# Projection copies moved from VectorE to ScalarE, and K weights prepared ahead of V weights in the first block

### What does this kernel compute?

```python
q, k, v = (proj(wq), proj(wk), proj(wv))          # 16 heads of 128
q = (q @ fq1_w.T + fq1_b) * (q @ fq2_w.T + fq2_b)
k = (k @ fk1_w.T + fk1_b) * (k @ fk2_w.T + fk2_b)
...
kv = jnp.cumsum(jnp.einsum('bhncd,bhnce->bhnde', kc, vc), axis=2)
o = inter + intra                                  # causal, in chunks of 64
x = _layernorm(x + rmsnorm(o) @ wo.T)
x = _layernorm(x + (silu(xq @ sign(W_g).T) * (xq @ sign(W_u).T)) @ sign(W_d).T)
```

### Which lines change?

The copies of the projections from PSUM (K and Q heads in `proj_evac`, V in `v_chains`) go to ScalarE instead of VectorE. In the loop over heads, block 0 now prepares the K weights of heads 0 and 1 ahead of the first V weights, as the other blocks did already; for these the order stays as it was.

```diff
         def proj_evac(h):
...
-                p.op(DV, lambda e, half=half, r2=r2, b=2 * r2 + half: e.tensor_copy(
+                p.op(AC, lambda e, half=half, r2=r2, b=2 * r2 + half: e.copy(
                     kqf[r2][:, half * 512:(half + 1) * 512], PS[b][:, :]),
                     reads=[psb[2 * r2 + half]], writes=[kqf_b[r2]])
...
-                p.op(DV, lambda e, tt=tt, js=js, bank=bank: e.tensor_copy(
+                p.op(AC, lambda e, tt=tt, js=js, bank=bank: e.copy(
                     vtm_v[:, tt, js * 512:(js + 1) * 512], PS[bank][:, :]),
                     reads=[psb[bank]], writes=[vtm_t[tt]])
...
-            if blk > 0:
-                proj_prep(W["wk"], 0, cache=wkT_hbm, cached=True)
-                proj_prep(W["wk"], 1, cache=wkT_hbm, cached=True)
-                v_prep(0, cached=True)
+            proj_prep(W["wk"], 0, cache=wkT_hbm, cached=(blk > 0))
+            proj_prep(W["wk"], 1, cache=wkT_hbm, cached=(blk > 0))
             for h in range(H):
-                if h % 4 == 0 and (blk == 0 or h > 0):
+                if h % 4 == 0:
                     v_prep(h // 4, cached=(blk > 0))
-                if blk == 0 and h == 0:
-                    proj_prep(W["wk"], 0, cache=wkT_hbm, cached=False)
-                    proj_prep(W["wk"], 1, cache=wkT_hbm, cached=False)
                 proj_head(W["wk"], h)
                 if h + 2 < H:
                     proj_prep(W["wk"], h + 2, cache=wkT_hbm, cached=(blk > 0))
                 proj_evac(h)
```

### Where does the old version spend its time?

How to read it: one execution, slowest core, us unless ns; L and a number is a source line. 1 busy time by engine, 2 the same in 40 slices (tenths; PEclk the granted TensorE clock), 3 DMA queues, 4 the chain that set the end, 5 groups by cost and what they waited for, 6 DMA issues and landing times.

```text
span 4610.9 us, 36762 instructions; the slowest of 8 cores (4537.9 to 4610.9 us)
## 1 busy us (share of the span) xinstructions
PE 2835.2 (61%) x12480; PEld 1247.4 (27%) x12480; DVE 1060.2 (23%) x2090; ACT 701.6 (15%) x995; POOL 172.2 (4%) x269
## 2 busy tenths in 40 slices
PE   0656467827864878732451047879696869686950
PEld 0222223313331333311120023334242324232420
DVE  0111311222231212354125621111111111201124
ACT  0000000000000001244001222222222222122210
POOL 0000000000000000000000000000000000000000
PEclk9988688968986989855775578989897989898985
DMA  6666521071135114311651168586767686677543
GB/s 99 135 146 138 109 74 46 33 146 46 37 86 106 48 53 78 60 19 24 127 101 54 55 115 143 103 139 95 131 93 127 84 134 108 112 102 117 101 91 118
DMA packets 768151, 430.50 MB, mean 93 GB/s; under 512 B 707552, under 2 KB 707552, under 8 KB 762848
## 3 DMA queue, kind: packets, MB, share of 16 engines
q0 software_dynamic: 57504, 201.48, 23.8%
q1 hardware_dynamic: 701824, 176.34, 22.1%
q10 hardware_dynamic: 8640, 50.34, 3.1%
HBM read 369.36 MB, written 33.55 MB: 87 GB/s over the span
## 4 chain that ended last, share of the span: by engine, by line
PE 41%; DMA 40%; DVE 8%; issue 5%; ACT 4%; SPq 2%; DVEq 0%; POOL 0%; ACTq 0%; POOLq 0%
PE ps L290 12%; PE ps L749 11%; DMA wdT<-wdsg 11%; PE ps L341 10%; DMA ringg<-sgn 5%; PE ps L793 5%; DMA ringu<-sgn 3%; DMA wTh<-wkT_hbm 3%; DMA xres<-xkv 2%; DMA xrow<-xkv 2%; DMA xbf<-xrow 2%; SPq L200 2%; DMA wvT<-wrow 1%; DMA wrow<-wk 1%; DMA wrow<-wo 1%
## 5 line engine op out<-in xcount | busy, mean ns | idle before, releaser
L290 PE MATMUL ps<-xbf,wTh 128*128 128x512 bf16 x2560 | 631.0, 409 | 360.7 <-DMA wTh<-wrow 225.8
L793 PE MATMUL ps<-wdT,pgr 128*128 128x512 bf16 x2048 | 490.0, 405 | 294.8 <-DMA wdT<-wdsg 294.8
L749 PE MATMUL ps<-xq_fm,ringg 128*128 128x512 bf16 x2048 | 473.2, 385 | 297.8 <-DMA ringg<-sgn 297.8
L749 PE MATMUL ps<-xq_fm,ringu 128*128 128x512 bf16 x2048 | 477.5, 388 | 41.9 <-DMA ringu<-sgn 41.9
L290 PEld LDWEIGHTS ps<-xbf,wTh 128*128 128x128 bf16 x2560 | 265.9, 104 | 707.4 <-issue 456.2
L341 PE MATMUL ps<-wvT,xbf 128*128 128x512 bf16 x2048 | 454.4, 385 | 0.0
L793 PEld LDWEIGHTS ps<-wdT,pgr 128*128 128x128 bf16 x2048 | 208.9, 103 | 575.9 <-issue 365.5
L749 PEld LDWEIGHTS ps<-xq_fm,ringg 128*128 128x128 bf16 x2048 | 202.4, 99 | 548.9 <-issue 314.8
L314 ACT ACTIVATE t1s<-ps,c_bk 128x512 f32<-128x512 f32 x128 | 87.9, 687 | 1522.5 <-DMA wTh<-wkT_hbm 1044.4
L300 DVE CAST kqf<-ps 128x512 bf16<-128x512 f32 x160 | 110.7, 692 | 851.9 <-PE ps L290 851.9
L758 DVE TENSOR_TENSOR pgr<-ps,gsb 128x512 bf16<-128x512 f32 x128 | 88.5, 692 | 922.5 <-PE ps L749 901.1
(11 more groups left out here) (96 smaller groups left out, 1326.7 us busy)
## 6 DMA issues: line engine op xcount, KB each, us to landing
wrow<-wg POOLq DMA_DIRECT2D x32, 1024.0 KB, 10.2
wrow<-wu POOLq DMA_DIRECT2D x32, 1024.0 KB, 8.9
wds<-wd POOLq DMA_DIRECT2D x64, 512.0 KB, 5.9
wTh<-wkT_hbm ACTq DMA_DIRECT2D x48, 512.0 KB, 3.3
wvT<-wvT_hbm ACTq DMA_DIRECT2D x12, 2048.0 KB, 7.8
xrow<-xkv POOLq DMA_DIRECT2D x16, 1024.0 KB, 8.1
wrow<-wv POOLq DMA_DIRECT2D x8, 1024.0 KB, 8.6
wvT_hbm<-wvT POOLq DMA_DIRECT2D x4, 2048.0 KB, 8.1
```

The lines of the kernel that those rows point to most:

```text
L290: fns = [lambda e, dt=dt, bank=bank, half=half, wTv=wTv: e.matmul(PS[bank][:, :], wTv[:, dt, :], xbf_v[:, dt, half * 512:(half + 1) * 512] ...
L749: fns = [lambda e, dt=dt, half=half, bank=bank, rv=rv: e.matmul(PS[bank][:, :], rv[:, dt, :], xq_v[:, dt, half * 512:(half + 1) * 512], st ...
L793: fns = [lambda e, rt=rt, tt=tt, bank=bank, wdT_v=wdT_v: e.matmul(PS[bank][:, :], pgr_v[:, rt, tt * 128:(tt + 1) * 128], wdT_v[:, rt, :], ...
```

### How long did it take before?

| what | value |
|---|---|
| median of 3 runs | 4622.74 us (4613.08 to 4774.5) |
| the profiled execution's own time | 4612.62 us |
| its span, slowest core (core 6) | 4610.9 us |
| TensorE matmuls, busy | 2835.2 us (61%) |
| VectorE, busy | 1060.2 us (23%) |
| ScalarE, busy | 701.6 us (15%) |
| granted clock of TensorE, mean, core 6 | 0.816 |

### What was predicted before the run?

TensorE was taken to set the K pass's end, its stalls set by ScalarE's queue. 55 + 15 + 13 + 6 - 5 = 84 us onto about 4618 us gave 4700 us, 1.7% slower, range 4660 to 4735 us.

### Did it help?

Slower: a run takes 0.92% more time than it did.

| what | before | after |
|---|---|---|
| median of 28 runs each, side by side | 4615.06 us (4585.78 to 4841.81) | 4658.69 us (4632.01 to 4893.3) |
| ratio | | 1.0092, 95% interval 1.007 to 1.0114 |
| span of the profiled execution, slowest core | 4610.9 us | 4640.5 us |
| mean span of its eight cores | 4570.2 us | 4616.6 us |
| start of the last Q projection matmul, mean of eight cores | 1918.4 us | 1980.5 us |

The kernel became 0.92% slower, about 42 us. Executions in which one die showed a lower granted clock stand in the medians and ranges of the table but not in the ratios and stage times, so of the profile of experiment E1, which is one, only cores 4 to 7 are used. The spans of the two slowest cores alone differ by only 30 us, since the slowest core of the profile before was an outlier of its own; the means over cores differ by 46 us.

The account below looks back on a forecast made before the run.

Parts of the forecast that it names:

- The main cause: K pass, cached blocks: both copies stand in ScalarE's queue between the landed load and t1s, 55 us in series.
- The step that failed first: 1.4 us a head: K pass, cached blocks: two copies at 687 ns lengthen each of 39 waits by 1.4 us, 55 us in all.
- The clock: K pass: a longer stall costs TensorE clock, an estimated 0.4 us a head, 39 times, 15 us.
- Heads without a load in the queue: Q pass, block 0, last heads of a block: one half's copy ahead of t1s, 0.45 us for some 30 heads, 13 us.
- V copies: The last V copy delays the next V load by 0.7 us nine times, 6 us.
- The relief of VectorE: VectorE's copies leaving it bring nothing, since nothing waits for it.
- The step that failed second: the order of block 0: Block 0: heads 0 and 1 run under the V load, third K load still queues behind it; credited 5 us.
- the largest term: K pass, cached blocks: two copies a head ahead of t1s, 39 x 1.4 = 55 us.

Follow-up runs that it names:

- E1: The changed kernel with each head's K or Q copies placed behind the feature map of the head before, still on ScalarE; 1.0009 of the kernel before (0.9969 to 1.0048).

### Why was the prediction right in direction and wrong in size?

**The main cause, as forecast.** The change made the kernel 0.92% slower (ratio 1.0092, interval 1.007 to 1.0114), because the copies of the K and Q projections now stand in ScalarE's queue between the landing of the next head's weights and t1s, the activation that the feature-map matmuls wait for. In the cached blocks (1 to 3) TensorE's stall grew from 4.1 us to 5.1 us per head, 39 times, and the Q pass, which follows them, ended 62 us later. Moving the same copies behind t1s, still on ScalarE, brought the pass back to within 3 us of the old end and the time to 1.0009 of before (0.9969 to 1.0048); that kernel keeps the new order of block 0, which alone measured 0.9981 (0.9954 to 1.0009). The kernel before with the K and Q copies alone on ScalarE reproduced the delay, 65 us. The Trainium skill, "PSUM — Partial Sum Buffer", section "Engine vs sequencer instructions", says that ScalarE's queue is strictly first in, first out. The trace agrees: in one head on core 6 the matmul that t1s reads was through near 705.0 us, the weights landed at 708.06 us, and t1s started only at 709.28 us, behind both copies; that is 1.22 us after the landing, against 0.25 us in a head of the kernel before.

**The step that failed first: 1.4 us a head.** The prediction charged two copies at 687 ns, the time of t1s on the same shape, 1.4 us a head and 55 us in all. The trace shows 0.97 us more in that head, and 1.0 us as the mean, 39 x 1.0 = 39 us. A ScalarE copy takes 586 ns, and the second starts right behind the first: from the start of the first to the start of t1s are 1.15 us (708.13 to 709.28 us). Beside this, the 0.25 us between the landing and t1s became 0.07 us between the landing and the first copy: 0.07 + 1.15 = 1.22 us. Why ScalarE starts sooner there was not tested. The row for a better guess was on the page before: the Silu out of PSUM on 128x512, an activation without a bias tile, took 594 ns, while t1s, 687 ns, reads its bias from one.

```profile
L755 ACT ACTIVATE gsb<-ps 128x512 f32<-128x512 f32 x128 | 76.0, 594 | 841.4 <-PE ps L749 841.4
```

The Trainium skill, "ScalarE: Activation LUTs", section "What ACT_TABLE_LOAD costs", gives 186 ns plus 0.833 ns an element for an activation with immediate scale and bias, which makes an estimate of 613 ns for 512 elements, and about 93 ns more for each per-partition operand. The trace agrees in the step, 687 - 594 = 93 ns, and measures the Silu 19 ns and the copy 27 ns shorter than the estimate.

**Terms that held.** The clock: estimated at 15 us, measured as 13.6 us more for the same K, V, Q and feature-map matmuls (mean of six cores), with a granted clock of 0.50 (1.2 GHz) at the start of a head behind a stall and 1.00 (2.4 GHz) at its end. The clock fell behind the shorter stall of before as well; only the longer stretch at the lower level is new (in one head of each kernel, 0.50 from 701.9 to 704.9 us before and from 711.4 to 715.4 us after). Heads without a load in the queue: predicted 0.45 us for 30, 13 us; the stall went from 0.74 to 0.98 us, 0.24 us for 40, about 10 us. V copies: predicted 6 us; with these alone on ScalarE the ratio was 1.0027 (1.0001 to 1.0054) and the Q pass ended 4.7 us later, no more than the 5.6 us between two kernels whose passes are the same. The relief of VectorE, 199 us of work, brought next to nothing, as forecast: TensorE's waits for the products on VectorE shrank by 3 us. The waits, 39 + 10 - 3 = 46 us, and the 14 us of slower matmuls make 60 of the 62 us at the end of the pass.

**The step that failed second: the order of block 0 and where it pays.** The prediction credited 5 us in block 0 itself. There it gave nothing: with the order alone the first V chain started at 188.2 us instead of 188.5 us. The two heads that are loaded earlier are held up by the third K load, which is now issued right behind the store of the V weights and takes 13.5 to 14.5 us, against 8.6 to 10.5 us before. What came with it lies some 2,170 us later, in the output projection, where the prediction put no change; no row before could tell it: the last load of output-projection weights takes 9.8 to 11.3 us instead of 18 to 28 us. In all three kernels with the new order every core shows the short load, in all five with the old order every core shows the long one, whichever engine does the copies. The stage from the first output-projection matmul to the first feed-forward matmul is 13 to 15 us shorter for it. The kernels' times do not show this clear of noise: the order alone measured 0.9981 of before (0.9954 to 1.0009), and all copies on ScalarE with the old order 1.0107 (1.0072 to 1.0142) beside 1.0092.

**The sum.** Predicted 84 us and 4700 us; measured 62 us at the end of the Q pass, 15 us given back in the output projection, 46 us left in the mean over cores and about 42 us in the slowest core's time. The forecast was slower, and it was; the median fell just outside the range, 1.3 us below its lower end of 4660 us, because the largest term was 16 us too large and the output projection, which no edit touches, gave back 15 us that stood nowhere in the sum.

**What stays open.** Why the order acts on that load. Three things go together in every trace. Where the load is long (all cores of the five kernels with the old order), the transpose that runs beside it is issued 0.17 to 0.22 us ahead of it and takes 16.0 to 26.6 us, and a packet of the instruction queue (q14) moves between 0.5 us ahead of the load's start and 3.5 us behind it. Where the load is short (all cores of the three kernels with the new order), the transpose is issued 0.46 to 0.48 us ahead and takes 6.6 to 8.1 us, and that packet moves 7.5 to 11.5 us behind the start. This is coincidence in the traces, without an exception, and not a cause that was tested: filling a tile on GpSimd ahead of the load, in the old order, left the lead at 0.2 us, the packet where it was and the load at 18.6 to 24.6 us.

### What carries over to other kernels?

Before work is moved to an engine because it is idle, look at what that engine's queue holds: if it issues loads and stands until they land, everything behind the load is serial with it, and moved work is paid wherever it stands ahead of the next thing that another engine waits for (here 0.97 us of the 1.15 us of two copies). Program order within the queue is the cheap cure: with the same copies behind t1s, the activation that the next matmuls wait for, the kernel measured 1.0009 of before instead of 1.0092. Size moved work by a row of the same engine with the same kinds of operands, not only the same shape.

### What did the runs show of the hardware that was not expected?

Two kernels that differ only in the order of a few transfers in their first 200 us showed a 1 MB load, issued at the same time to 0.1 us (2355.48 and 2355.55 us on core 6) beside transposes of the same buffers, taking 23.28 us in one and 9.88 us in the other, and so on every core and in every profile of the same order. The total does not show it clear of noise (0.9981, interval 0.9954 to 1.0009). A stage that no edit touches can therefore move by 13 to 15 us, and stage times, not the total alone, show it. ScalarE's 128x512 copy out of PSUM took 586 ns, VectorE's 692 ns.
